# A routed expert block: bias and gelu in one ScalarE operation per chunk, and one VectorE operation behind the second matmul

### What does this kernel compute?

```python
x = x + tanh(g_xattn[0]) * xattn(layernorm(x), ctx_768, Wq, Wk, Wv, Wo, bo)
xn = layernorm(x)
probs = softmax(xn @ Wr)                       # 8 experts
idx, p_max = argmax(probs), max(probs)
h = gelu(xn @ W1[e] + b1[e])                   # exact gelu
out = p_max * onehot(idx) . (h @ W2[e] + b2[e])
x = x + tanh(g_ffn[0]) * out
```

### What was edited?

ScalarE now reads the W1 product out of PSUM and applies gelu with b1 as its bias, in four operations of 128x128 per tile in place of one of 128x512; each releases its chunk of the W2 matmuls. VectorE's addition of b1 is gone. VectorE forms b2 times gate plus residual before the W2 product is there, and one operation follows the product. The gate takes the factor tanh(g_ffn), in an operation of its own per pair, and GpSimd's multiplication of b2 is gone.

```diff
         def gate(dve, r):
             dve.wait_ge(lsum_ready, r + 1)
-            nc.vector.reciprocal(rows[:, bass.ds(2 * r, 2), GATE:GATE + 1], lsum[:, :].unsqueeze(2)).then_inc(gate_ready, 1)
+            nc.vector.reciprocal(inv_lsum[:, :], lsum[:, :]).then_inc(inv_ready, 1)
+            dve.wait_ge(inv_ready, r + 1)
+            nc.vector.tensor_scalar(rows[:, bass.ds(2 * r, 2), GATE:GATE + 1], inv_lsum[:, :].unsqueeze(2), tg[:, 1:2], None,
+                                    ALU.mult).then_inc(gate_ready, 1)
...
-                if isinstance(j, int) and j == 1:
-                    pool.wait_ge(b2_in, 16)
-                    pool.wait_ge(tanh_ready, 1)
-                    nc.gpsimd.tensor_tensor(b2_bc[:, :], b2_bc[:, :], tg[:, 1:2].to_broadcast([P, E * D]), ALU.mult)\
-                        .then_inc(b2_scaled, 1)
...
             def gelu(k, uses):
-                act.wait_ge(hbias_ready[k], uses)
+                act.wait_ge(h_ready[k], uses)
...
-                nc.scalar.activation(hid[:, k % 2, :, :].rearrange("p c k -> p (c k)"),
-                                     hbias[:, k % 2, :, :].rearrange("p c k -> p (c k)"), ACT.Gelu)\
-                    .then_inc(hid_ready[k], 1)
+                for c in range(FC):
+                    nc.scalar.activation(hid[:, k % 2, c, :], bank[:, 2 + k % 2, c * P:(c + 1) * P], ACT.Gelu,
+                                         bias=w1_sb[:, k, F + c:F + c + 1]).then_inc(hid_ready[k], 1)
...
             def outputs(k, uses, w2_at):
-                pe.wait_ge(hid_ready[k], uses)
                 if not (k < 2 and isinstance(uses, int) and uses < 2):
-                    pe.wait_ge(ybias_ready[(k - 2) % NW], uses - (k < 2))
+                    pe.wait_ge(eout_ready[(k - 2) % NW], uses - (k < 2))
                 for c in range(FC):
+                    pe.wait_ge(hid_ready[k], FC * (uses - 1) + c + 1)
...
-            def add_b1(k, uses):
...
             def finish(j, k, uses, b2_at):
...
+                nc.vector.scalar_tensor_tensor(base[:, k % 2, :], b2_bc[:, bass.ds(b2_at, D)], erows[:, k, GATE:GATE + 1],
+                                               erows[:, k, 0:D], ALU.mult, ALU.add).then_inc(base_ready[k], 1)
                 dve.wait_ge(y_ready[k], uses)
-                nc.vector.scalar_tensor_tensor(ybias[:, k % 2, :], bank[:, 4 + k % 2, 0:D], tg[:, 1:2],
-                                               b2_bc[:, bass.ds(b2_at, D)], ALU.mult, ALU.add).then_inc(ybias_ready[k], 1)
-                dve.wait_ge(ybias_ready[k], uses)
-                nc.vector.scalar_tensor_tensor(eout[:, k, :], ybias[:, k % 2, :], erows[:, k, GATE:GATE + 1], erows[:, k, 0:D],
-                                               ALU.mult, ALU.add).then_inc(eout_ready[k], 1)
+                dve.wait_ge(base_ready[k], uses)
+                nc.vector.scalar_tensor_tensor(eout[:, k, :], bank[:, 4 + k % 2, 0:D], erows[:, k, GATE:GATE + 1],
+                                               base[:, k % 2, :], ALU.mult, ALU.add).then_inc(eout_ready[k], 1)
```

More of the change, by code:

```diff
@@ L162, in flamingo_block @@
         w1_sb = sb("w1_sb", [P, NW, F + FC])
-        hbias = sb("hbias", [P, 2, FC, P])
         hid = sb("hid", [P, 2, FC, P])
-        ybias = sb("ybias", [P, 2, D])
+        base = sb("base", [P, 2, D])
+        inv_lsum = sb("inv_lsum", [P, 2])
         eout = sb("eout", [P, NW, D])
@@ L190, in semk @@
             return [sem(f"{name}{k}") for k in range(NW)]
-        memsets, consts, setup_ready, setup_act, setup_dve, tanh_ready, bo4_ready, b2_scaled = sems(
-            "memsets", "consts", "setup_ready", "setup_act", "setup_dve", "tanh_ready", "bo4_ready", "b2_scaled")
+        memsets, consts, setup_ready, setup_act, setup_dve, tanh_ready, bo4_ready, inv_ready = sems(
+            "memsets", "consts", "setup_ready", "setup_act", "setup_dve", "tanh_ready", "bo4_ready", "inv_ready")
         stats1_ready, mv1_ready, var1_ready, rstd1_ready = sems("stats1_ready", "mv1_ready", "var1_ready", "rstd1_ready")
@@ L215, in flamingo_block @@
         exn_ready, exT_psum, exT_ready = semk("exn_ready"), semk("exT_psum"), semk("exT_ready")
-        h_ready, hbias_ready, hid_ready = semk("h_ready"), semk("hbias_ready"), semk("hid_ready")
-        y_ready, ybias_ready, eout_ready, stored = semk("y_ready"), semk("ybias_ready"), semk("eout_ready"), semk("stored")
+        h_ready, hid_ready = semk("h_ready"), semk("hid_ready")
+        y_ready, base_ready, eout_ready, stored = semk("y_ready"), semk("base_ready"), semk("eout_ready"), semk("stored")
         HPB = H // HPC
@@ L486, in load_three @@
                 for i in range(n):
-                    sp.wait_ge(hbias_ready[k + i], q)
+                    sp.wait_ge(hid_ready[k + i], FC * q)
                     load_w1(k + i, w1_at[i])
@@ L910, in hidden @@
                 if not (k < 2 and isinstance(uses, int) and uses < 2):
-                    pe.wait_ge(hbias_ready[(k - 2) % NW], uses - (k < 2))
+                    pe.wait_ge(hid_ready[(k - 2) % NW], FC * (uses - (k < 2)))
                 for c in range(FC):
@@ L1191, in slot @@
                     normalise_rows((k + 3) % NW, q + 1 + (k + 3) // NW)
-                if whole or j + 1 < NJ:
-                    add_b1((k + 1) % NW, q + 1 + (k + 1) // NW)
-            dve.wait_ge(b2_scaled, 1)
+            dve.wait_ge(b2_in, 16)
             for k in range(3):
                 normalise_rows(k, 1)
-            add_b1(0, 1)
             slots(dve, slot, b2_at_i, lag=1)
```

### What does the profiler show before the change?

How to read it: one execution, slowest core, us unless ns; L and a number is a source line. 1 busy time by engine, 2 the same in 40 slices (tenths; PEclk the granted TensorE clock), 3 DMA queues, 4 the chain that set the end, 5 groups by cost and what they waited for, 6 DMA issues and landing times.

```text
span 165.4 us, 3653 instructions
## 1 busy us (share of the span) xinstructions
PE 133.8 (81%) x904; PEld 110.5 (67%) x905; DVE 123.2 (74%) x442; ACT 77.0 (47%) x351; POOL 72.9 (44%) x97
## 2 busy tenths in 40 slices
PE   7759997999589897979597469299999998899810
PEld 2436765688568676768496223199989897898800
DVE  0077799599999999998948687158888786887810
ACT  1212287849488888788821040024343434434300
POOL 5020074227362859394855562003453444444440
PEclk9987999999999999999959759969999999999995
DMA  5692003980000000000000101695475676570000
GB/s 126 161 303 47 0 0 110 300 230 2 4 0 0 18 18 18 16 20 16 16 33 20 35 33 33 184 287 172 133 216 145 199 177 198 172 178 21 31 0 0
DMA packets 15001, 15.20 MB, mean 92 GB/s; under 512 B 3216, under 2 KB 10361, under 8 KB 14986
## 3 DMA queue, kind: packets, MB, share of 16 engines
q1 hardware_dynamic: 12776, 12.62, 28.3%
q0 software_dynamic: 1248, 2.14, 3.8%
q10 hardware_dynamic: 962, 0.27, 0.7%
HBM read 12.34 MB, written 3.13 MB: 94 GB/s over the span
## 4 chain that ended last, share of the span: by engine, by line
PE 41%; DVE 18%; issue 17%; POOL 14%; DMA 5%; SPq 2%; POOLq 0%; DVEq 0%
PE bank L913 13%; PE bank L922 12%; POOL expert_rows L566 5%; PE bank L725 4%; DMA x_sb<-in_x_dram 4%; DVE xn L347 4%; PE bank L905 2%; POOL probs L550 2%; POOL mv L559 2%; PE bank L752 2%; PE bank L783 2%; DVE vw L256 2%; POOL out_dram L609 2%; DVE xn L303 2%; PE bank L765 1%
## 5 line engine op out<-in xcount | busy, mean ns | idle before, releaser
L639 ACT ACTIVATE probs<-bank,negmax 128x77 f32<-128x77 f32 x128 | 39.7, 358 | 3.4 <-DVE negmax L315 3.4
L609 POOL DMA_INDIRECT out_dram<-eout,token_i x23 | 22.3, 970 | 37.3 <-DVE eout L1183 37.3
L639 ACT ACTIVATION_READ_ACCUMULATOR probs<-bank,negmax 128x1 f32 x128 | 30.8, 241 | 0.0
L550 POOL TENSOR_TENSOR probs<-probs,rsum 128x616 f32<-128x616 f32 x16 | 19.3, 1209 | 21.4 <-DVE rsum L321 21.3
L689 ACT ACTIVATE hid<-hbias 128x512 f32<-128x512 f32 x23 | 14.5, 630 | 28.7 <-DVE hbias L1169 28.7
L913 PE MATMUL bank<-exT,w_sb 128*128 128x128 f32 x184 | 26.1, 288 | 0.0
L922 PE MATMUL bank<-w_sb,hid 128*128 x184 | 24.5, 276 | 0.6 <-ACT hid L689 0.6
L913 PEld LDWEIGHTS bank<-exT,w_sb 128*128 128x128 f32 x184 | 23.7, 202 | 0.3
L922 PEld LDWEIGHTS bank<-w_sb,hid 128*128 128x128 f32 x184 | 22.4, 192 | 1.0 <-issue 1.0
L783 PE MATMUL bank<-vw,probsT 128*128 128x128 f32 (+3 forms) x160 | 21.7, 285 | 0.6 <-DVE rows L326 0.6
L783 PEld LDWEIGHTS bank<-vw,probsT 128*128 128x128 f32 (+1 forms) x160 | 20.1, 200 | 1.1 <-issue 1.1
(11 more groups left out here) (123 smaller groups left out, 216.8 us busy)
## 6 DMA issues: line engine op xcount, KB each, us to landing
w_sb<-in_W1b_dram SPq DMA_DIRECT2D x23, 258.0 KB, 3.3
erows<-expert_rows SPq DMA_DIRECT2D x23, 66.0 KB, 2.6
x_sb<-in_x_dram SPq DMA_DIRECT2D x4, 256.0 KB, 6.8
expert_rows<-pad SPq DMA_DIRECT2D x8, 66.0 KB, 3.9
b_bc<-in_L_ffn_b_dram SPq DMA_DIRECT2D x1, 512.0 KB, 4.0
out_dram<-eout,token_i POOLq DMA_INDIRECT x23, 2.9
wqT<-in_Wq_t_dram ACTq DMA_DIRECT2D x1, 256.0 KB, 4.4
wo_sb<-in_L_xattn_Wo_dram SPq DMA_DIRECT2D x1, 256.0 KB, 7.0
```

The costliest lines, as they stand in the source:

```text
L550: nc.gpsimd.tensor_tensor(v, v, rsum[:, s, :].unsqueeze(2).to_broadcast([P, H, L]), ALU.mult)\
L609: nc.gpsimd.indirect_dma_start(out_rows, bass.IndirectOffsetOnAxis(token_i[:, k:k + 1], 0), eout[:, k, :], None, bounds_check=NTOK - 1, oo ...
L639: step = nc.scalar.activation(probs[:, s, h * L:(h + 1) * L], src, ACT.Exp, bias=negmax[:, s, h:h + 1], accum_out=expsum[:, s, h:h + 1])
```

### How fast was the old version?

| What | Value |
|---|---|
| Median of 3 runs | 168.46 us |
| Profiled execution, span | 165.4 us |
| TensorE (PE) matmuls busy | 133.8 us, 81% |
| VectorE (DVE) busy | 123.2 us, 74% |
| ScalarE (ACT) busy | 77.0 us, 47% |
| GpSimd (POOL) busy | 72.9 us, 44% |
| L1169 DVE, b1 added to 128x512 from PSUM, x23 | 688 ns each |
| L689 ACT, gelu of 128x512, x23 | 630 ns each |
| L683 ACT, copy of 128x128 from PSUM, x23 | 265 ns each |
| L1180 DVE, first of the two finishing operations, x23 | 351 ns each |

### What did the forecast say?

The prediction took TensorE's matmuls to bound the expert stage and VectorE, with no idle time, the attention stage. Its terms, -0.4 - 1.8 + 1.4 = -0.8 us, gave 167.7 us; it predicted 167.6 us, range 165.2 to 169.8 us.

### Did it help?

Change in run time: -2.7%.

The changed kernel took 161.68 us, the median of 4 runs (160.45 to 164.33); the kernel before took 167.62 us in the 4 runs beside it. The ratio is 0.9725, with a 95% interval of 0.9672 to 0.9777: 4.6 us faster (3.7 to 5.5 us on 167.62 us). The ratio is not that of the two medians, because it compares fast runs alone: the run of 164.33 us had a mean granted clock of 0.92, the other three 0.93 to 0.95. The profiled executions are 165.4 us before and 158.6 us after, 6.8 us apart.

The account below looks back on a forecast made before the run.

Parts of the forecast that it names:

- slots of the expert stage: Expert stage: TensorE's own matmuls fill each slot, 0.11 + 0.89 + 0.89 = 1.89 us, before and after; no gain.
- last product and stores: Kernel's end: final W2 product about 0.8 us earlier, but GpSimd spaces the last three stores 1.79 us apart; minus 0.4 us.
- b2 multiplication: Attention stage: GpSimd's multiplication holds up two VectorE normalisations, 3.08 us against 0.59 us elsewhere; removing it gives back about 1.8 us.
- gates: Attention stage, VectorE: each gate becomes a reciprocal and a dependent operation, about 0.18 us more, eight times; plus 1.4 us.
- the slot stays at 1.89 us, and the lighter VectorE buys nothing there: Expert stage: ScalarE's 1.33 us a slot stays below TensorE's 1.89 us; TensorE needs the gelus a whole slot later.
- The strongest case for slower: Expert stage: four TensorE waits per W2 product, 0.25 us a slot in 12 slots, 3 us, 170.7 us; slower by over 2%: 0.08.

### Why was the prediction wrong?

The forecast was 167.6 us, no change to speak of; the kernel became 4.6 us faster. By the two profiled executions, without the two parts in which the granted clock differs, the terms of the forecast's sum came out like this:

| Term | Forecast, us | Found, us |
|---|---|---|
| slots of the expert stage | 0 | -3.4 |
| last product and stores | -0.4 | -1.0 |
| b2 multiplication | -1.8 | -1.6 |
| gates | +1.4 | +1.9 |
| sum | -0.8 | -4.1 |

**The step that failed** was "the slot stays at 1.89 us, and the lighter VectorE buys nothing there", taken for the whole expert stage, with the reason that TensorE needs the gelu only a whole slot later. It is true of a full slot, and a lighter VectorE in itself indeed buys nothing: with an operation of the removed size put back on VectorE the time from the first W2 product's start to the last one's end was 42.76 us, against 42.74 us without it. But the stage is not only full slots. Every three slots or so TensorE reads the next W2 addresses into registers, a load of 0.785 us, and in the kernel before it then stood idle for 0.20 to 0.77 us, six times, 2.55 us in all, and its next matmuls were longer. The forecast took its slot from the full ones, gave these gaps no term, and did not ask what the load itself waits for.

**The main cause of the gain** is that these loads now start early enough to hide. TensorE's instructions go in order, so the address load can start only when the last wait ahead of it, the one on the gelu's result, has passed and the product behind that wait has been handed on. At the place that was read closely in both profiles, that wait was for the whole result before, 0.34 us ahead of the product, and the load began 0.56 us before the product's end, too late to hide. In the changed kernel the gelu comes a little earlier, because VectorE's b1 addition no longer stands before it (0.55 us ahead), and TensorE waits chunk by chunk, so that only the last quarter of the product has to be handed on when the last chunk lands. The load begins 1.1 us before the product's end, and there the gap is gone; of all the idle time at the loads one piece of 0.15 us is left. Together with the last product this took the time from the first W2 product's start to the last one's end from 47.06 to 42.74 us: 3.4 of the 4.3 us lie ahead of the last product, 0.9 us in it.

The loads' own start times bear the order out. At that place, behind a single wait, the load started 0.84 us after the gelu's result in each of four kernels (before the change, and in three variants whose gelu came 0.47, 0.55 and 1.1 us ahead of the product), so it follows the wait and not the product; behind the last of four waits it started 0.48 us after it. The other loads say the same: behind a single wait each place has its own delay, 0.53 to 1.14 us, within 0.03 us in all five kernels that have one, and behind four waits the same place has 0.2 to 0.5 us less. What the delay of a place depends on was not looked into. The runs show each part, by the same time from the first W2 product's start to the last one's end:

- The gelu half of the change alone (bias and gelu in one operation per chunk, no b1 addition) gave 42.81 us, the other half alone (shorter finish, gate, no b2 multiplication) 46.89 us and a time ratio of 1.0017 (0.9967 to 1.0068).
- With one wait for all four chunks in place of four, at the same gelu, it was 45.44 us: 2.7 of the 4.3 us are the waits per chunk, 2.0 at the loads and 0.7 in the last product. The other 1.6 us go with the gelu's earlier result and with VectorE being out of the path; no run splits these two, but the idle times that this kernel still had were 0.17 to 0.33 us shorter than before the change, about the 0.21 us by which the gelu was earlier.
- With one wait and the result 1.1 us ahead of the product (b1 left out) it was 42.61 us. So it is not the number of waits that counts, but how early the last one lets the load go.
- Without the address loads on TensorE the kernel before fell from 47.06 to 44.84 us, and without VectorE's loads of b2 addresses as well to 43.46 us. VectorE's load stood ahead of the b1 addition, and so of the gelu. The change takes that out of the path too.

The Trainium skill, DMA: Bandwidth & Descriptors, section Latency and other measured facts, gives such a load a floor of about 600 ns and says that the compiler unrolls it four times by default to amortise it. The median here is 785 ns, above that; the shortest of the nine was 308 ns, below it, and there the measurement decides. The two loads of a single address took 308 and 321 ns, the seven of three addresses 764 to 967 ns.

**The end** was under-sized: 0.4 us foreseen, 1.0 us found. The forecast saw that the last product would come about 0.8 us earlier, and that is what it did (0.88 us), but left it out because it took 1.79 us for GpSimd's own pace between stores. That pace was no floor: the last two stores start 1.27 us apart after the change. From the end of the last product to the end of the last store's issue it was 2.70 us before and 2.57 us after.

**The b2 multiplication** was judged rightly: 1.8 us foreseen, 1.59 us found. Two normalisations of VectorE took 3.08 us while GpSimd multiplied b2, and 1.49 us without it; with the gelu half of the change alone, where the multiplication stayed, they took 3.08 us again. The 0.59 us that the pair takes elsewhere is not reached; another GpSimd operation of 1.22 us, begun 0.07 us before them, still runs beside them. The Trainium skill, SBUF — State Buffer, section Who interferes with whom, says that GpSimd and VectorE's operations in its two-port modes exclude each other through a shared pair of ports for a whole instruction, and counts tensor_scalar among them. The trace agrees: VectorE's normalisations ended 0.1 us behind GpSimd's multiplication (42.47 and 42.38 us).

**The gates** were under-sized: 1.4 us foreseen, 1.9 us found between the second pair and the first rows of the expert stage. The added operation on 128x2 takes 0.228 us, and from the reciprocal to the operation behind the gate it is 0.33 to 0.36 us in six pairs and 0.53 us in two, in place of 0.07 to 0.12 us. The lead over the kernel before falls from 3.06 us at the first gate to 1.43 us at the last.

**The strongest case for slower**, four waits per product on values in registers at 0.25 us a slot, did not come: the full slots inside the loop stayed at 1.89 us, and the line of the W2 product has 92 register operations before and after, of 46 ns, as one was already there for each chunk's W2 address.

**The clock.** The two profiled executions are 6.8 us apart, and 2.7 us of it lie where the granted clock differs: 0.94 against 1.00 of the full 2.4 GHz in the first 30 us (16 setup matmuls took 6.11 against 4.41 us), and 0.59 against 1.00 from 106 to 110 us, behind an idle time of 3.06 us before and 2.01 us after. Other kernels of this study had 0.58 (no address loads) and 1.00 (the half without the gelu) in that second place. What sets it was not looked into.

### What carries over to other kernels?

When an engine with a fixed order of instructions is the limit, look at the slots where it loads addresses or turns a loop, not only at the full ones, and ask which wait stands ahead of that load: work that lands a few tenths of a microsecond earlier, or waits split so that most of the work is handed on before the last one, can hide a load that no busy share shows. A busy engine costs nothing while nobody on the path waits for it, and an operation as small as 128x2 on an engine with hardly any idle time can cost more than its own 0.23 us, because the next one waits for it.

### What was not expected of the hardware?

- A register load of TensorE of 0.785 us has no part in its busy time; where it doesn't hide, it shows as idle time with the releaser "issue", and the first matmuls behind the gap are longer (transpose 0.30 against 0.11 us, W1 product 0.95 to 1.11 against 0.89 us in the chain). At the place without a gap after the change they were 0.21 and 1.06 us; why is open.
- Four gelus of 128x128 out of PSUM take 0.367 us each by the row, but 1.14 us together, 0.26 us from start to start; one of 128x512 takes 0.60 us.
- A store by indirect DMA can follow another after 1.27 us on GpSimd, where the kernel before never had less than 1.79 us in its last three.
